# A two-layer sequence block on one core: new issue orders, four token mixes in one TensorE piece, table sets chosen by the piece

## The edit

- PE_ORDER, ACT_ORDER, DVE_ORDER, POOL_ORDER, SP_ORDER and BANK are written anew. Lags on TensorE now run from 0 to 4, so there are 20 turns, 12 of them full. A full turn holds the same pieces as before, but for the two of the next point.
- xp0 and xp1 become one piece xp, whose eight matmuls go round four row tiles and four banks.
- The pieces learnt and squashed are gone. TABLES names the set of each piece that needs one, and the set is loaded where a piece needs another than the last one loaded, in every turn, partial ones too.
- gsq and g_rs move from the keys' buffer kk to og. K on ScalarE waits for the products (kv) and rk of the group before in place of its cen; gsq waits for O of the group before; gn no longer waits for it.
- In TensorE's pieces the wait for the bank comes after the waits for the data.

Each moved or changed wait of the same kind is shown once; the new orders stand whole.

```diff
-BANK = {"q": 4, "k0": 5, "k1": 7, "v0": 4, "v1": 0, "bias": 3, "s0": 3, "s1": 1, "s2": 6, "s3": 0, "t0": 2, "t1": 0, "t2": 5, "t3": 4, "a0": 6, "s4":
-        1, "s5": 6, "s6": 7, "s7": 2, "t4": 0, "t5": 5, "t6": 3, "t7": 7, "a1": 3, "o": 1, "rms": 6, "w0": 4, "w1": 7, "c": 2, "w2": 7, "w3": 3,
-        "mean0": 0, "var0": 2, "maa": 0, "x0": 7, "x1": 6, "td1": 3, "td2": 0, "K": 1, "x2": 1, "x3": 4, "V": 3, "R": 1, "x4": 4, "G": 5, "coef": 6,
-        "red": 4, "cen": 5, "gvar": 2, "O": 3, "mean1": 7, "var1": 4, "fk": 5, "fr": 7, "fv": 6}
-PE_ORDER = """1:tr3 1:tr2 2:K 3:O 2:x4 2:td2 1:va0 3:mean1 1:tr5 2:R 1:tr6 3:var1 1:tr4 1:tr7 0:q 1:va1 0:k0 1:o 0:k1 0:v0 1:rms 2:G 0:sc0 1:w0 1:w1 1:c0 1:w2 1:c1
-2:ga0 1:w3 1:c2 1:c3 3:fk 1:mean0 2:coef 2:ga1 0:bias 1:var0 3:fr 0:tr0 2:cen 3:fv 1:maa 2:gvar 1:xp0 1:xp1 0:v1 1:td1 0:sc1 1:V 0:tr1"""
-ACT_ORDER = """4:relu 2:sq0 2:lnr0 3:row1 2:sh0 3:gsq 4:squashed 4:tr 2:th 3:learnt 3:lng 2:squashed 2:tw 1:vv1 1:learnt 1:ex4 2:V 3:gu 1:ex5 1:pt1 1:pt3 2:K 1:ex6
-2:e1 1:ex7 3:sq1 1:ev0 2:decay 1:pt5 2:R 3:lnr1 1:pt7 1:ev1 0:qt 1:ysq 0:kt1 0:kt0 3:sh1 1:lna 0:vv0 1:squashed 1:ge0 2:G 1:ge1 0:learnt 0:ex0 0:ex2
-1:squashed 1:ge2 1:row0 1:ge3 0:learnt 0:ex3 1:first 0:ex1"""
-DVE_ORDER = """1:mx7 1:pt2 3:res 3:hm1 1:in5 2:tm4 3:ct1 1:in6 1:in7 3:hv1 1:at0 1:pt6 1:pt4 3:nm1 2:kv0 2:kv1 1:at1 2:kv2 2:st0 2:st1 1:y 1:ysum 2:kv3 2:kv4 0:mask
-3:sx1 1:yn 2:st2 2:st3 0:mx0 0:mx1 0:mx2 2:kv5 2:kv6 3:xf0 2:st4 3:xf1 2:st5 1:fold1 2:kv7 0:in0 2:gate 1:fold2 2:st6 0:mx3 2:st7 1:x1 1:hm0 0:fold0
-1:ct0 2:bonus 1:hv0 2:sum 1:nm0 0:in1 0:pt0 1:sx0 1:z 3:fin 1:tm0 1:tm1 1:tm2 0:in2 0:in3 1:tm3 2:gn 0:mx4 0:mx5 0:in4 0:mx6 2:og"""
-POOL_ORDER = """2:xm3 1:pn4 1:pn5 2:xm4 1:pn6 1:pn7 2:rk 2:rs0 2:rs1 2:rs2 2:rs3 2:rs4 2:rs5 0:pn0 2:rs6 2:rs7 3:act 0:pn1 3:fin 1:xm0 1:xm1 1:xm2 0:pn2 0:pn3"""
-SP_ORDER = """2:load1 3:spread 4:store 1:load0 1:row0 1:xa 0:h 1:s0 2:row1 0:mask"""
+TABLES = {"ex": LEARNT, "lna": LEARNT, "lnr": LEARNT, "lng": LEARNT, "e": LEARNT, "decay": LEARNT,
+          "ge": SQUASHED, "th": SQUASHED, "tw": SQUASHED, "G": SQUASHED, "tr": SQUASHED}
+
+
+BANK = {"q": 6, "k0": 2, "k1": 3, "v0": 5, "v1": 7, "bias": 4, "s0": 6, "s1": 7, "s2": 2, "s3": 4, "t0": 7, "t1": 1, "t2": 2, "t3": 5, "a0": 3, "s4":
+        3, "s5": 0, "s6": 6, "s7": 4, "t4": 0, "t5": 5, "t6": 6, "t7": 2, "a1": 0, "o": 5, "rms": 0, "w0": 0, "w1": 3, "c": 0, "w2": 6, "w3": 5,
+        "mean0": 7, "var0": 0, "maa": 2, "x0": 5, "x1": 2, "x2": 3, "x3": 0, "td1": 4, "td2": 5, "K": 1, "V": 7, "R": 0, "x4": 1, "G": 2, "coef": 1,
+        "red": 6, "cen": 6, "gvar": 4, "O": 7, "mean1": 4, "var1": 1, "fk": 4, "fr": 5, "fv": 0}
+PE_ORDER = """3:coef 4:fk 2:var0 4:fr 3:ga1 4:fv 1:tr0 1:tr1 2:maa 3:cen 2:xp 3:gvar 1:v1 1:tr3 2:td1 2:x4 1:sc1 2:V 2:K 1:tr2 3:O 2:R 1:va0 1:tr5 1:tr6 1:tr4 1:tr7
+3:mean1 2:td2 1:bias 1:va1 0:k0 3:var1 1:o 0:q 0:k1 1:rms 0:v0 0:sc0 1:w0 1:w1 1:w2 1:w3 1:c0 1:c1 1:c2 1:c3 2:ga0 2:G 1:mean0"""
+ACT_ORDER = """1:ex7 2:K 2:R 1:pt5 1:ev0 3:row1 1:pt7 2:e1 3:sq1 1:ev1 2:decay 3:lnr1 1:ysq 0:qt 0:kt1 0:kt0 1:lna 0:vv0 3:sh1 0:ex0 0:ex1 1:ge0 1:ge1
+1:ge2 1:ge3 0:ex2 0:ex3 2:G 1:sq0 1:lnr0 3:relu 1:sh0 3:tr 1:first 1:th 0:pt1 2:gsq 2:lng 0:row0
+1:tw 0:vv1 2:gu 0:ex4 1:V 0:pt3 0:ex5 0:ex6"""
+DVE_ORDER = """2:ysum 4:nm1 3:kv2 3:st1 2:yn 3:st2 1:mx0 1:mx1 3:kv3 4:sx1 3:kv4 4:xf0 4:xf1 3:st3 3:st4 3:kv5 1:mx2 1:mx3 3:st5 3:kv6 2:fold1 3:kv7 1:in0 2:fold2
+3:st6 2:x1 2:hm0 2:ct0 3:st7 2:hv0 3:gate 3:bonus 2:nm0 1:in1 2:sx0 2:z 1:in2 1:pt0 3:sum 1:in3 4:fin 2:tm0 2:tm1 2:tm2 3:gn 2:tm3 1:mx4 2:tm4 3:og
+1:mx5 1:in4 1:mx6 1:pt2 1:mx7 1:in5 3:res 1:in6 0:mask 1:in7 3:hm1 1:pt6 1:pt4 1:at0 3:ct1 3:hv1 1:at1 2:kv0 2:kv1 1:fold0 2:st0 1:y"""
+POOL_ORDER = """3:rs5 3:rs6 3:rs7 4:act 1:pn1 1:pn2 1:pn3 4:fin 2:xm0 2:xm1 2:xm2 2:xm3 1:pn4 1:pn5 1:pn6 1:pn7 2:rk 2:xm4 2:rs0 2:rs1 2:rs2 2:rs3 2:rs4 0:pn0"""
+SP_ORDER = """3:spread 0:h 4:store 0:mask 0:load0 1:s0 1:xa 0:row0 3:row1 0:load1"""
...
-        rk, bonus, gsq, g_rs = z, gt, kk, kk
+        rk, bonus, gsq, g_rs = z, gt, og, og
...
+                    wait(pe, norm_made, g, u + 1)
                     to = opened(g, f"t{u}")
-                    wait(pe, norm_made, g, u + 1)
...
-                elif piece in ("xp0", "xp1"):
-                    pair = (0, 1) if piece == "xp0" else (2, 3)
-                    to = [opened(g, f"x{n}") for n in pair]
+                elif piece == "xp":
                     taken(pe, g, "maa")
+                    to = [opened(g, f"x{n}") for n in range(4)]
                     for m in range(HALVES):
-                        for i, n in enumerate(pair):
+                        for n in range(4):
                             f = ORDER[n]
                             rows = slice(DM * f, DM * f + DM)
-                            last = mm(to[i][:, m * T:(m + 1) * T], maa2_sb[rows, f, m * P:(m + 1) * P], th[rows, :], start=True, stop=True)
+                            last = mm(to[n][:, m * T:(m + 1) * T], maa2_sb[rows, f, m * P:(m + 1) * P], th[rows, :], start=True, stop=True)
                             if m == 1:
                                 last.then_inc(filled_by(g, f"x{n}"), 1)
                 elif piece == "x4":
+                    taken(pe, g, "maa")
...
+            loaded = [None]
...
-                if piece == "learnt":
-                    sc.preload_act_table_set(LEARNT)
-                elif piece == "squashed":
-                    sc.preload_act_table_set(SQUASHED)
-                elif piece == "qt":
+                table = TABLES.get(piece.rstrip("0123456789"))
+                if table and table != loaded[0]:
+                    loaded[0] = table
+                    sc.preload_act_table_set(table)
...
                 elif piece == "K":
-                    taken(sc, g - 1, "cen")
+                    wait(sc, kv_made, g, 0)
+                    wait(sc, rk_made, g, 0)
                     copy(g, "K", flat(kk))
...
                 elif piece == "gsq":
-                    wait(sc, kv_made, g, RH)
-                    wait(sc, rk_made, g, 1)
+                    ready(sc, g - 1, "O")
                     ready(sc, g, "cen")
                     fn(flat(gsq), bank(g, "cen"), ACT.Square).then_inc(gsq_made.sem, 1)
...
                 elif piece == "gn":
-                    ready(ve, g - 1, "O")
                     wait(ve, gsq_made, g, 1)
                     wait(ve, grstd_made, g, 1)
                     tt(flat(og), bank(g, "cen"), flat(g_rs), ALU.mult).then_inc(freed_by(g, "cen"), 1)
```

More of the change, by code:

```diff
@@ L374, in project, with average @@
                 return last
[L376 to L380, removed]
+            def average(g, name, src):
+                return mm(opened(g, name)[:, 0:T], mat("mean256"), src[:, :], start=True, stop=True)
             def piece_of(g, piece):
                 if piece in ("q", "k0", "k1", "v0", "v1"):
-                    to = opened(g, piece)
                     if g == 0:
@@ L388, in piece_of @@
                 if piece == "q":
-                    project(to, "q", [h_sb[:, k, :, S:KEYS] for k in range(HALVES)]).then_inc(filled_by(g, "q"), 1)
+                    project(opened(g, "q"), "q", [h_sb[:, k, :, S:KEYS] for k in range(HALVES)]).then_inc(filled_by(g, "q"), 1)
                 elif piece in ("k0", "k1"):
                     m = int(piece[1])
+                    to = opened(g, piece)
                     for k in range(HALVES):
@@ L414, in piece_of @@
                         pe.wait_ge(fills.sem, FILLS)
+                    wait(pe, mask_made, g, 1)
+                    for name in ("q", "k0", "k1"):
+                        taken(pe, g, name)
                     to = [opened(g, f"s{PAIRS * bp + r}") for r in range(PAIRS)]
-                    wait(pe, mask_made, g, 1)
-                    for name in ("k0", "q", "k1"):
-                        taken(pe, g, name)
                     for n in range(4):
@@ L445, in piece_of @@
                         taken(pe, g, f"t{PAIRS * bp + r}")
+                    to = opened(g, f"a{bp}")
                     for n in range(4):
@@ L454, in piece_of @@
                         pe.wait_ge(ld_w[1].sem, 16)
-                    to = opened(g, "o")
                     for bp in range(2):
                         taken(pe, g, f"a{bp}")
-                    project(to, "o", [attn[:, :, k, :] for k in range(HALVES)]).then_inc(filled_by(g, "o"), 1)
+                    project(opened(g, "o"), "o", [attn[:, :, k, :] for k in range(HALVES)]).then_inc(filled_by(g, "o"), 1)
                 elif piece == "rms":
-                    average(g, "rms", ysum, ysum_made).then_inc(filled_by(g, "rms"), 1)
+                    wait(pe, ysum_made, g, 1)
+                    average(g, "rms", ysum).then_inc(filled_by(g, "rms"), 1)
                 elif piece in ("w0", "w1", "w2", "w3"):
@@ L464, in piece_of @@
                         pe.wait_ge(folded.sem, 4)
-                    to = opened(g, piece)
                     wait(pe, normed, g, 1)
```

(19 more changed lines are left out.)

22 lines of the change are left out of this document (8 added, 14 removed), and 2 rows, old and new, of the table OPENS.

## The program it belongs to

```python
# layer 1
attn = softmax(where(mask, q @ k / DH, -inf)) @ v
a = attn @ out_w + out_b + residual
out = gelu(rmsnorm(a) @ mlp_w1 + mlp_b1) @ mlp_w2 + mlp_b2 + residual
# layer 2
xa = ln(x); sx = shifted(xa) - xa
xxx = einsum(tanh((xa + sx * maa_x) @ maa_w1), maa_w2)      # five mixes
xk, xw, xv, xr, xg = xa + sx * (maa_stack + xxx)
w = exp(-exp(time_decay + tanh(xw @ td_w1) @ td_w2))
s = k * v + w * s ; out = r . (u * k * v + s)               # per token
x1 = x + groupnorm(out) * silu(xg @ Wg.T) @ Wo.T
x2 = ln(x1) mixed ; y = x1 + sigmoid(xr2 @ Wfr.T) * (relu(xk2 @ Wfk.T) ** 2 @ Wfv.T)
```

## Where the time went without the edit

| | us |
|---|---|
| median of 3 runs | 1078.44 (1077.7 to 1078.94) |
| profiled execution | 1078.59 |
| its span, first to last instruction | 1076.8 |
| TensorE busy | 979.2 (91%) |
| ScalarE busy | 762.3 (71%) |
| VectorE busy | 753.3 (70%) |
| GpSimd busy | 500.2 (46%) |

### One profiled run, no edit

One profiled execution on the slowest core, in us unless ns is written; L12 is line 12 of the kernel. 1 busy time (PEld: TensorE's weight loads), 2 busy tenths in 40 slices (PEclk: granted clock), 3 DMA queues, 4 the chain that ended last, 5 costly groups with the idle time before them and its releaser, 6 DMA issues.

```text
span 1076.8 us, 18987 instructions
## 1 busy us (share of the span) xinstructions
PE 979.2 (91%) x6760; PEld 735.7 (68%) x6760; DVE 753.3 (70%) x1275; ACT 762.3 (71%) x2040; POOL 500.2 (46%) x391
## 2 busy tenths in 40 slices
PE   5879989999999999999999999999999999978544
PEld 3657667776777777776777777776777777765423
DVE  2345859687786869687786869687786869685562
ACT  4566776877878786877778786877878786865422
POOL 0205544545545554545545554545545554543340
PEclk9888999999999999999999999999999999999777
DMA  3505133150606142150606043150606043150500
...
DMA packets 37116, 60.91 MB, mean 57 GB/s; under 512 B 10464, under 2 KB 13088, under 8 KB 36896
## 3 DMA queue, kind: packets, MB, share of 16 engines
...
## 4 chain that ended last, share of the span: by engine, by line
PE 80%; DVE 6%; ACT 5%; POOL 5%; issue 4%; DMA 0%; POOLq 0%; DVEq 0%; SPq 0%; ACTq 0%
PE psum L373 36%; PE psum L476 10%; PE psum L393 5%; PE psum L437 5%; PE psum L380 4%; POOL xm L977 4%; PE psum L399 3%; PE psum L449 3%; PE psum L492 2%; PE psum L423 2%; PE psum L505 2%; PE psum L546 1%; PE psum L561 1%; ACT probs L625 1%; PE psum L552 1%
## 5 line engine op out<-in xcount | busy, mean ns | idle before, releaser
L994 POOL TENSOR_TENSOR rs<-st,rr 128x512 f32<-128x512 f32 x128 | 206.5, 1629 | 226.6 <-DVE st L924 196.7
L969 POOL TENSOR_TENSOR probs<-probs,rsum 128x512 f32<-128x512 f32 x128 | 146.7, 1157 | 181.6 <-DVE rsum L813 181.6
L625 ACT ACTIVATE probs<-psum,neg_max 128x128 f32<-128x128 f32 x512 | 182.6, 388 | 7.4 <-DVE neg_max L808 7.0
L924 DVE TENSOR_TENSOR_SCAN st<-decay,kv 128x512 f32<-128x512 f32 x128 | 163.6, 1301 | 0.5 <-POOL rs L994 0.5
L373 PE MATMUL psum<-xm,w_sb 128*128 128x256 f32 x512 | 126.1, 391 | 4.3 <-POOL xm L977 4.1
L373 PE MATMUL psum<-y,w_sb 128*128 128x256 f32 x512 | 121.5, 385 | 0.0
L476 PE MATMUL psum<-hid,w_sb 128*128 128x256 f32 x512 | 118.4, 379 | 0.5 <-ACT hid L654 0.5
L977 POOL TENSOR_TENSOR xm<-tmp,xs 128x512 f32<-128x512 f32 x80 | 93.2, 1183 | 54.5 <-DVE tmp L902 43.5
L625 ACT ACTIVATION_READ_ACCUMULATOR probs<-psum,neg_max 128x1 f32 x512 | 116.5, 228 | 0.0
L373 PEld LDWEIGHTS psum<-y,w_sb 128*128 128x128 f32 x512 | 94.8, 190 | 27.4 <-issue 15.8
L373 PEld LDWEIGHTS psum<-xm,w_sb 128*128 128x128 f32 x512 | 96.4, 196 | 20.7 <-issue 8.1
...
...
## 6 DMA issues: line engine op xcount, KB each, us to landing
vb<-vr SPq DMA_DIRECT2D x128, 256.0 KB, 7.5
...
```

The costliest lines, as they stand in the source:

```text
L625: last = fn(probs[:, u % PROBS, n, :], bank(g, f"s{u}")[:, n * P:(n + 1) * P], ACT.Exp, bias=neg_max[:, u % PROBS, n:n + 1], accum_out=sum ...
L924: nc.vector.tensor_tensor_scan(st[:, n % 2, :], decay[:, :, :, :].rearrange("p h b s -> p (h b s)"), kv[:, j, :, :].rearrange("p b s -> p ...
L969: tt(probs[:, u % PROBS, :, :], probs[:, u % PROBS, :, :], rsum[:, u % PROBS, :].unsqueeze(2).broadcast_to([P, 4, KEYS]), ALU.mult).then_i ...
L994: tt(rs[:, (RH * g + n) % RS, :], st[:, n % 2, :], flat(rr), ALU.mult).then_inc(rs_made.sem, 1)
```

## A guess before measuring

TensorE's fixed-order queue was taken to bound the kernel, losing a little to waits each turn and much at both ends. Start 17.3, filling 151, twelve turns 714 and draining 167 make 1049.3 us of span; plus 1.8, 1051; range 1036 to 1071.

## Measured

New time over old: 0.9735, so faster.

The changed kernel takes 1047.66 us (median of four, 1046.6 to 1049.5) against 1078.11 for the kernel before: ratio 0.9735, 95% interval 0.971 to 0.976. Its profiled execution took 1047.43 for a span of 1045.64, so 1.8 lie around the span, as before. The forecast was 1051.

The account below looks back on a forecast made before the run.

Parts of the forecast that it names:

- rival 1: Only the full turns gain; filling and draining stay at 157.9 and 175.0 us, giving 1066; chance 0.17.
- rival 4: Old waits go but as much returns elsewhere and the ends cancel: 60.5 us a turn again, 1078; chance 0.06.
- xp: Merging xp0 and xp1 on TensorE is worth 0, since it already runs four tiles at once; bounds 0 and 0.55 per turn.
- Rival 2: xp halves because the old pairs ran two tiles at a time, saving 0.54 us a turn: 1042; chance 0.04.
- Tile changes: TensorE makes one more change of tile shape per turn (19 for 18), costing 0.15 us (0.1 to 0.25).
- The 58.8 unstalled: Length in us of a full turn in TensorE's old order without its four stalls: 60.5 less 1.74.
- Waits: TensorE's four old waits (td1, sc1, V, var0) go; new stalls of 0.35 us before var0 and 0.25 before sc1 appear.
- VectorE's stretch: VectorE's work between o and mean0 takes 22.5 us against 23.8 of TensorE pieces: slack 1.3, so no wait.
- rival 3: GpSimd crowds VectorE between y and hm0, delaying mean0 by 4.7 us a turn: slower, 1107; chance 0.08.
- Filling: From sc0 of group 0 to sc0 of group 3: 7 us less (bounds -11 and +1), to 151.
- Draining: From sc0 of group 15 to the end: 8 us less (bounds -11 and +1), to 167.
- Tables: Choosing table sets by piece changes nothing in full turns; one load of 1.3 us goes in filling, one in draining.

Follow-up runs that it names:

- the reductions: Changed kernel with unused VectorE reductions added ahead of x1 each turn: 1048.66 us with one over 1024 columns, 1072.38 us with one over 2048 and one over 1024.
- after_loads: Changed kernel with the two superfluous table loads of group 0 put back, ahead of ex2 and ex4: 1046.12 us.

## Afterwards

### Why the prediction was right, point by point

**What bounds the kernel: right.** Idle time of TensorE and its order in the full turns were worth 20.1 of the 31.2 us of span, the ends the other 11.1. So rival 1, with the ends as before, and rival 4, with the full turns as before, fell.

**xp: right.** 1.16 busy before, 1.15 after, and the split costs nothing. Rival 2 fell.

**Tile changes: the step that failed.** It put 0.15 on a turn for one more change, reading x4 as a 64-row piece like td2, as the list of pieces under "The kernel before" has it too. The trace of before has x4 as 32\*128,

```profile
519.48 0.71 PE L515 MATMUL psum<-th,maa_sb 32*128 32x128 f32 x8
```

and td2 as 64\*128, so they never shared a tile; in the new order x4 and sc1 share 32\*128. Counted over one full turn of each trace, the mask's 1\*128 with them, there are 21 changes before and 20 after: one fewer. For row tiles the price was half of what the runs show, 0.2 a change. The 58.8 unstalled became 58.47, not 58.95: 0.48 of the 0.63 by which the turn of 58.87 beat 59.5. One change less at 0.2 in place of 0.15 more is 0.35 of it, an estimate; the rows show 0.09 of the 0.2 directly, as x4 takes 0.64 to td2 in the kernel before (520.12 in the earlier trace rows) and 0.55 to sc1 with three buffers for tm. The rest, 0.13 or more, is not broken down. Part of it is overlap that was lost where no idle shows, which the sum of four waits left out: fk ahead of mean0 took 1.88 to the next start in the old turn (554.73 to 556.61), and takes 1.72 in the new one, ahead of var0. The Trainium skill (TensorEngine Tiling (Array Packing), Key Properties) says that changing the tiling mode drains TensorE; by that rule, correctly counted, this part spoke for the change, and the trace agrees with 0.2 a change of row tile.

**Waits: right in place, var0 mis-sized.** td1's and V's are gone and sc1's 0.25 came out at 0.24, though with the lost overlap, which that step left out, it cost 0.40. var0's 0.35, a choice between 0 and 1.1, was 0: the scan took 1.13 to the next start, uncrowded, and ScalarE's square hid in it.

**VectorE's stretch: right.** Slack 1.3 by the groups' means; the rows show 1.38, the reductions 1.3. GpSimd's crowding, rival 3's reason, was in the means already.

**Filling: the total near, the reasons wrong.** -7 was put on group 0's way: q behind o 3.3, fold0 1.8, one load 1.3. That way got no shorter (sc0 of group 0 to sc0 of group 1: 36.4 for 36.1). q moved, but k0 stood there in its place and paid the lower clock. The loads were mis-sized, two for one, and after_loads shows that even 1.6 lost there can vanish in the clock. What was gained, 4.8, came in the next two turns: 57.4 for 60.1, and 59.7 for 61.8; twice the full turn's 1.7 is 3.4 of that. TensorE waited for no DMA behind the first h, as forecast for SyncE's queue.

**The start: missed.** "The same five pieces first" held, but not in the same order: with k0 first, q came later, then ScalarE's kt, and sc0 waited 1.31.

**Draining: right.** -8 forecast, -7.9 measured. By its steps: sc0 to V of group 15 1.8 less (2 forecast), V to ga1 3.7 (up to 5.1, less a part for G, fk and fr), ga1 to O 2.0 (1.3). Putting the old way back tested the second alone; the other two are read from the rows.

**Tables: mechanism right, size low.** Nothing in full turns, as said. At the ends 2.6 were booked; alone they give 9.3. They and the new orders do not add: in the profiled executions the tables alone shorten the ends by 11.2 us of span, and the whole change does by 11.1. In the changed kernel the filling's two loads are worth nothing measurable, while the draining place, load and order together, is worth 4.2. How the ends' gain divides between tables and orders therefore has no single answer here, and why the changed kernel's filling stayed at a low clock longer (0.66 from 40 to 50 us) stays open.

Together: turns 7.5 better than forecast, filling and start 3.7 worse, draining even: 1047.4 for 1051. That the total came so near is in part luck, as these two errors have opposite signs.
